# Mask products of a causal and of a local attention stage, in full tiles and in half tiles

## The diff under test

In the causal stage, one mask product of 128 rows for each half a becomes two of 64 rows, on the rows of the half to which the score products of that half belong. The first takes the upper 64 lines of the triangle over all 128 columns, the second the lower 64 lines over the last 64 columns. In the local stage, each of the two mask products of 128 by 128 becomes two of 64 by 64, one for the lower and one for the upper half of the output's partitions. The constants are built accordingly, before the first sequence, and the local stage's PE program gets one separate semaphore increment for each group.

```diff
@@ causal_attention, constants on GpSimd
+            for a in range(2):
+                r = slice(HALF * a, HALF * a + HALF)
+                pool.wait_ge(consts_made, 10 + 2 * a)
+                pool.affine_select(out=mask_half[r, :], in_=mask_half[r, :], compare_op=ALU.is_ge, fill=MASKED, base=0,
+                                   pattern=[[-1, P]], channel_multiplier=1).then_inc(consts_made, 1)
+                pool.affine_select(out=half_of[r, :], in_=half_of[r, :], compare_op=ALU.not_equal, fill=1.0, base=HALF,
+                                   pattern=[[-1, P + HALF]], channel_multiplier=1).then_inc(consts_made, 1)
...
@@ causal_attention, scores
-                for a in range(2):
-                    last = pe.matmul(x[:, a, 0:len(js) * w].rearrange("p (j s) -> p j s", s=w)[:, :, i * P:w], ident_bf[:],
-                                     mask_ts[:].rearrange("p (a c) -> p a c", a=1).to_broadcast([P, len(js), P]),
-                                     start=False, stop=True, skip_group_check=True)
+                for first in (0, HALF):
+                    for a in range(2):
+                        r, n = halves(a), P - first
+                        last = pe.matmul(x[:, a, 0:len(js) * w].rearrange("p (j s) -> p j s", s=w)[:, :, i * P + first:w],
+                                         half_of[r, HALF - first:HALF - first + P],
+                                         mask_half[r, 0:n].rearrange("p (a c) -> p a c", a=1).to_broadcast([HALF, len(js), n]),
+                                         start=False, stop=True, skip_group_check=True)
...
@@ local_layers, constants on GpSimd
-            made(pool.memset(mask_q[LOW, 0, 0:WIN], MASKED))
-            made(pool.tensor_copy(mask_q[LOW, 0, WIN:P], span[LOW, WIN:P]))
-            made(pool.tensor_copy(mask_q[LOW, 1:TT, :], wide(LOW, 0, P, TT - 1)))
-            made(pool.tensor_copy(mask_q[UP, :, :], wide(UP, WIN, SPAN, TT)))
+            made(pool.memset(mask_q[:, 0, 0:WIN], MASKED))
+            for rows, first in ((LOW, 0), (UP, WIN)):
+                made(pool.tensor_copy(mask_q[rows, 0, WIN:P], span[rows, first + WIN:first + P]))
+                made(pool.tensor_copy(mask_q[rows, 1:TT, :], wide(rows, first, first + P, TT - 1)))
...
@@ local_layers, scores
                 x, full = to_fill(pe, "scores", p, l, b)
+                pe.sem_inc(scores_begun, 1)
                 for a in range(2):
-                    pe.matmul(x[:, a, :], ident_bf[:], mask_q[:].rearrange("p i c -> p (i c)"), start=True, stop=True)
+                    r = half_rows(a)
+                    pe.matmul(x[LOW, a, :], ident_bf[r, r], mask_q[r].rearrange("p i c -> p (i c)"), start=True, stop=True)
+                    pe.matmul(x[UP, a, :], ident_bf[r, r], mask_q[r, 1:2, :].to_broadcast([DH, TT, P]), start=True, stop=True)
```

More of the change, by code:

```diff
@@ L306, in causal_attention @@
         sin = sb("sin", [P, TT, QK1])
-        mask_ts = sb("mask_ts", [P, P], BF16)
+        mask_half = sb("mask_half", [P, P], BF16)
+        half_of = sb("half_of", [P, P + HALF], BF16)
         xn = sb("xn", [P, TT, D])
@@ L344, in causal_attention @@
         flow = Banks(PLAN1, bank_of, filled, freed)
-        LOADS, CONSTS_MADE = 16, 12
+        LOADS, CONSTS_MADE = 16, 16
         transfers = lambda b, slot: (b - slot) * 8
@@ L400, in _ @@
         def _(pool):
-            for t, val in [(ident, 0.0), (ident_bf, 0.0), (mask_ts, 0.0), (qpack, 0.0), (kpack, 0.0), (v, 1.0), (idle, 0.0)]:
+            for t, val in [(ident, 0.0), (ident_bf, 0.0), (mask_half, 0.0), (half_of, 0.0), (qpack, 0.0), (kpack, 0.0), (v, 1.0),
+                           (idle, 0.0)]:
                 pool.memset(t[:], val).then_inc(consts_made, 1)
-            pool.wait_ge(consts_made, 7)
+            pool.wait_ge(consts_made, 8)
             for t in (ident, ident_bf):
@@ L406, in _ @@
                                    pattern=[[-1, P]], channel_multiplier=1).then_inc(consts_made, 1)
-            pool.affine_select(out=mask_ts[:], in_=mask_ts[:], compare_op=ALU.is_ge, fill=MASKED, base=0,
-                               pattern=[[-1, P]], channel_multiplier=1).then_inc(consts_made, 1)
+            for a in range(2):
[5 more added lines that the diff above has]
+                                   pattern=[[-1, P + HALF]], channel_multiplier=1).then_inc(consts_made, 1)
+            pool.wait_ge(consts_made, 14)
             for e in range(2):
@@ L860, in local_layers @@
          squared, ss_made, a_made, b_made, c_made, scaled, v_shifted, maxed, exp_made, lengths_limited,
-         length_logs, seeded, var_logs, var_seeded, dve_step) = (
+         length_logs, seeded, var_logs, var_seeded, scores_begun, dve_step) = (
             sem("b_" + n) for n in
@@ L864, in local_layers @@
             squared ss_made a_made b_made c_made scaled v_shifted maxed exp_made lengths_limited
-            length_logs seeded var_logs var_seeded dve_step""".split())
+            length_logs seeded var_logs var_seeded scores_begun dve_step""".split())
         filled = {name: sem(f"b_{name}_filled") for name in bank_of}
@@ L869, in local_layers @@
         ATTN_LOADS, TAB_LOADS, FFN_LOADS = 1, 3, 10
-        CONSTS_MADE = 17
+        CONSTS_MADE = 18
         block = ctx.enter_context(nc.Block())
```

## The program it belongs to

```python
# causal attention: 16 heads of 8, 4 groups of keys
scores = einsum('bhtd,bhsd->bhts', q, k) / scale
scores = where(tril(ones((t, t))), scores, -inf)
attn = einsum('bhts,bhsd->bhtd', softmax(scores), v)
# local attention: 8 heads of 64, windows of 64 tokens and the window before, two layers
sim = einsum('bhwid,bhwjd->bhwij', bq, bk)
mask = (i < j) | (i > j + WINDOW) | (j == -1)
attn = softmax(where(mask, -finfo.max, sim))
out = einsum('bhwij,bhwjd->bhwid', attn, bv)
```

## The kernel as it stood

| what | value |
|---|---|
| time, median of 3 runs | 2346.62 us (2346.45 to 2359.24) |
| the profiled execution: span | 2345.2 us |
| PE (TensorE matmul) busy | 2106.0 us (90%), 19389 instructions |
| PEld (TensorE weight load) busy | 1356.7 us (58%) |
| DVE (VectorE) busy | 1792.4 us (76%) |
| ACT (ScalarE) busy | 1629.6 us (69%) |
| POOL (GpSimd) busy | 1377.0 us (59%) |
| L648, the causal mask products: forms of 128, 256 and 512 columns | 512, 128 and 64 instructions |
| L1278, the local mask products of 512 columns | 129 recorded of 256 |

### Its profile

The page is one execution under the profiler, slowest core; times in us unless marked ns, Lnnn a source line. Parts: engine busy times, 40 slices in busy tenths (PEclk is TensorE's granted clock), DMA queues, the critical chain, the costliest instruction groups (busy, mean ns, idle before and its releaser), DMA issues. The chain is left out here.

```text
span 2345.2 us, 55664 instructions
## 1 busy us (share of the span) xinstructions
PE 2106.0 (90%) x19389; PEld 1356.7 (58%) x19516; DVE 1792.4 (76%) x3455; ACT 1629.6 (69%) x3312; POOL 1377.0 (59%) x2085
## 2 busy tenths in 40 slices
PE   2999999999999368999999999999999999999971
PEld 1555555555555246666666666666666666666641
DVE  2788787787877266888888888886888788787736
ACT  1676576666767346888878878776877787777745
POOL 3587687777876675465564655554564564564403
PEclk8999999999999668999999999999999999999985
DMA  1000001000100101101001010111011001001014
GB/s 35 2 20 24 16 15 29 15 15 15 29 15 10 37 17 47 32 18 33 16 16 32 16 32 16 27 34 31 18 26 26 18 21 31 18 17 34 18 33 112
DMA packets 50491, 59.34 MB, mean 25 GB/s; under 512 B 8144, under 2 KB 43392, under 8 KB 48256
## 3 DMA queue, kind: packets, MB, share of 16 engines
q1 hardware_dynamic: 50304, 56.58, 9.7%
HBM read 17.90 MB, written 8.39 MB: 11 GB/s over the span
## 5 line engine op out<-in xcount | busy, mean ns | idle before, releaser
L974 POOL TENSOR_TENSOR b_part_b<-b_raw,b_tabs 128x256 f32<-128x256 f32 x512 | 431.8, 873 | 326.5 <-ACT b_raw L1033 291.8
L983 POOL TENSOR_TENSOR b_qk<-b_qk,b_part_b 128x1024 f32<-128x1024 f32 x128 | 332.4, 2597 | 282.5 <-DVE b_qk L1133 275.3
L1133 DVE TENSOR_TENSOR b_qk<-b_raw,b_tabs 128x512 f32<-128x512 f32 x256 | 282.2, 1141 | 0.1
L417 POOL TENSOR_TENSOR a_idle<-a_idle 128x1 f32<-128x1 f32 x432 | 83.3, 193 | 232.2 <-ACT a_probs L511 163.4
L1234 PE MATMUL b_work<-b_w_high,b_h_high 128*128 128x512 f32 x384 | 190.6, 496 | 29.6 <-DVE b_h_low L1123 19.0
L468 POOL TENSOR_SCALAR_AFFINE_SELECT a_probs<-a_probs 128x256 f32<-128x256 f32 x512 | 204.5, 411 | 0.0
L579 DVE TENSOR_REDUCE a_qpack<-a_pc 128x2 f32<-128x768 f32 (+1 forms) x128 | 139.4, 1089 | 61.6 <-PE a_pc L648 60.0
L1261 PE MATMUL b_work<-ident,b_qk 128*128 128x128 f32 x1024 | 161.3, 289 | 25.9 <-issue 15.7
L1305 PEld LDWEIGHTS b_work<-b_v_even,b_pT 128*64 128x64 f32 x2048 | 138.5, 139 | 78.4 <-issue 75.8
L679 PE MATMUL a_work<-a_probs,a_v 128*32 128x512 f32 (+3 forms) x2048 | 182.8, 453 | 1.1 <-POOL a_probs L468 0.8
L1060 ACT COPY b_pT<-b_work 128x512 f32<-128x512 f32 x256 | 155.5, 608 | 35.9 <-PE b_work L1295 35.8
(11 more groups left out here) (206 smaller groups left out, 5481.1 us busy)
## 6 DMA issues: line engine op xcount, KB each, us to landing
b_v_even<-b_v SPq DMA_DIRECT2D x32, 528.0 KB, 4.4
b_v_even<-b_v SPq DMA_DIRECT2D x32, 396.0 KB, 5.8
a_x_in<-in_L_attn_x SPq DMA_DIRECT2D x16, 256.0 KB, 3.2
a_x_again<-in_L_attn_x SPq DMA_DIRECT2D x16, 256.0 KB, 3.3
x_scratch<-a_x SPq DMA_DIRECT2D x16, 256.0 KB, 2.4
out<-c_y SPq DMA_DIRECT2D x4, 1024.0 KB, 5.4
b_w_raw<-in_L_ffn_wqkv SPq DMA_DIRECT2D x2, 768.0 KB, 4.4
b_tabs<-tab SPq DMA_DIRECT2D x2, 512.0 KB, 4.1
```

Source lines behind the costliest of these rows:

```text
L974: last = pool.tensor_tensor(part_b[:, x, :].rearrange("p (h d) -> p h d", d=DH)[:, :, lo:lo + DH // 2], raw[:, i % 2, x, :].rearrange("p ( ...
L983: pool.tensor_tensor(qk[:, i], qk[:, i], part_b[:], ALU.add).then_inc(c_made, 1)
L1133: last = dve.tensor_tensor(qk[:, i, x, :].rearrange("p (h d) -> p h d", d=DH), raw[:, i % 2, x, :].rearrange("p (h d) -> p h d", d=DH), ta ...
```

## On the chip

The edit saved 1.2% of the run time.

The kernel with the change takes 2322.1 us (median of 4 runs, 2321.42 to 2322.23) against 2347.36 us, a ratio of 0.988 with a 95% interval of 0.9858 to 0.9903: 25 us faster. (The median of before is that of four runs here, with one run more than in the table ahead of the prediction.)

What follows compares the result with a forecast made beforehand. PE was taken to bound both stages; 36 + 9 + 26 + 3 - 15 = 59 us saved, a third returning as waits, left about 39 us: 2308 us, range 2275 to 2342 us.

Steps and rivals of the forecast that it cites:

- faster by over 1%: Whole kernel: the outcome given chance 0.76, against 0.18 for within 1% and 0.06 for slower by over 1%.
- The price of a change of tile mode: PE's list, both stages: about 0.09 us a change; 400 causal changes vanish for 36 us, 96 local for 9 us.
- The local group: Local stage: four quarter masks pass in the time of one, saving about 0.2 us in 128 groups, 26 us.
- The rival: Increment drains PE in 128 local groups, weight loads hold short masks, causal groups 0.3 us longer: about 2375 us; chance 0.06.
- The loss on short causal masks: Causal stage, 256 groups of 128 columns: four short products at 0.034 to 0.05 us replace two in 0.12, losing 15 us.
- A third of the gain returns as waits: Whole kernel: PE's order interlocks with DVE, ACT and GpSimd, so a third returns and about 39 us remain.

## Review

### Why the prediction was right, and where it was not

The prediction was 2308 us in a range of 2275 to 2342 us, with faster by over 1% as the likely side. It took TensorE for the bound, summed 59 us that would go from the list of products it works through in order, and let a third of them return as waits. The kernel took 2322.1 us against 2347.36 us. Side and range held, though the interval of the ratio ends at 0.9903, just short of 1%; the gain was 25 us, not 39.

The main cause of the gain is the causal stage. Its mask products now run in the tile mode of the scores around them, PE (TensorE's matmuls) changes mode less often, and an undisturbed sequence takes 42.35 us instead of 43.98 us. The local stage begins 30 us earlier, and what follows is 5 us longer than before. With the causal part alone the kernel took 2324.95 us, 22 us less than before, and with the local part alone 2353.98 us, 7 us more.

Point by point:

- **The price of a change of tile mode, 0.09 us, was right.** Two 128-column masks took 0.12 us ahead of a product in their own mode and 0.21 us ahead of another; the four short ones take 0.10 and 0.18 us. Groups that lost two changes became 0.21 us shorter, those that lost one 0.12 us, those that lost none 0.03 us. No run took the modes apart from the length of the masks; these differences do. The Trainium skill ("TensorEngine Tiling (Array Packing)", section "Key Properties") says that a change of tiling mode drains the engine and that different tiles load and multiply in parallel; the trace agrees with both, with these 0.09 us and with four quarter masks that start within 0.01 us.
- **The local group was sized well, a little low.** I had 0.2 us for the masks and 0.07 us on average for the mode; a group became 0.35 us shorter in three cases of four and 0.25 us in the one that loses no change of mode. The rival, in which the separate increment in front drains TensorE and short masks take 0.1 us each, fell: with the increment the masks start 0.15 us after the product before them, and short masks take 0.025 us.
- **The loss on short causal masks had the wrong sign.** The prediction let four short products take 0.14 to 0.20 us instead of the 0.12 us of two long ones, and lost 15 us on 256 groups. They take 0.10 us, a gain of some 5 us. The 64 groups with masks of 256 columns had no term; those with a product in half tiles behind them became 0.26 us shorter, more than their two changes of mode. PE's list in the causal stage became 51.5 us shorter, where 24 us were summed. About half of it came through there: with TensorE's loops written out in both kernels, the causal stage ended 27.4 us earlier. In the profile new waits stand beside it, as PE for GpSimd's selected probabilities, 7.0 us in 16 times instead of 0.8 us in 2.
- **"A third of the gain returns as waits" was too little, and hid where.** PE's list became 93 us shorter in the two stages, not 59 us, and with the loops written out 41.6 us came through: more than half returned. In the local stage PE's list became 41.6 us shorter, and 0.33 us in a sequence, about 11 us in all, came through. Two thirds of the rest end in one wait (0.67 us of 0.97 us in a sequence): PE needs VectorE's residual, and VectorE's start of it did not move (21.23 us after the opening of the sequence, before and after). Three of the four score groups lie ahead of that wait. With quarter masks in the last group alone, the sequence took 41.8 us, as with all four, against 42.12 us before.
- **The step that failed is a term that the sum did not have:** the code of TensorE's loop. The sum gave the added instructions no price beyond their own work. In the kernel before, every second sequence of the causal stage and of the second local layer was 4 to 6 us longer than its neighbours, 48.1 us in all, with TensorE idle while the profile shows nothing that it waited for; the first local layer had no such stall. With the change it had five, 20.0 us, while the others shrank by 6 us. With TensorE's loops written out the stalls went, 46.5 us before and 62.6 us after, and the change was then worth 41.6 us (2301.12 to 2259.55 us). That the 39 us of the prediction lie near these 41.6 us is luck: a saving summed too low (59 for 93 us) met a return taken too low (a third for more than half). The stalls then took 14 us of it by their excess, 16 us by the written-out kernels.

That the stalls are fetches of the loop's code is shown by two things together. Without a backward branch there is no stall. And with the loops the instruction queue moves 9 packets of 16 KB in a pass with a stall and none in a pass without one: before the change it is silent for the 440 us in which the first local layer's loop goes round without a stall, and after the change it moved 40 packets in 390 us there. Packets alone do not stall TensorE: the written-out kernels moved 158 and 165 of them, against 151 and 199 with loops. The Trainium skill's sentence on taken branches ("Runtime: NRT & Kernel Launch", section "Instruction fetch mechanics") fits this, except for its window of two blocks: the first layer's loop, of 1789 recorded instructions, was held whole.

What stays open is when a loop of nearly this length is held. The added instructions are not the only condition: the first local loop with the very code of before stalled once in five passes behind the longer causal code (in the one execution with a trace), and 148 instructions put ahead of the local stage, meant to cure the first layer, left its five stalls in place and made those of the second layer longer, for 2353.01 us.

VectorE's residual stays in its place because the pair of products ahead of it is stretched while GpSimd works: 3.05 us before, 3.37 us after. In 27 sequences of each kernel the first of the pair ends 0.55 us after a GpSimd product's end, whether it began 1.0 or 0.7 us behind that product's start. This is read from the traces; no run moved the GpSimd product.

### What to carry to other kernels

Look for the mode of the products on both sides of a small TensorE product before choosing its shape: here four half-tile masks cost less than two full ones, although there are more of them. Before a gain in an in-order list is multiplied by its count, find the wait behind each place: only what lies behind the last fixed wait of a cycle shortens it. And before instructions are added to a hardware loop, compare odd and even iterations in the profile of before: an idle time with the releaser "issue" at the top of the body, with packets on the instruction queue in the same pass, says that the loop's code is fetched again, and that added instructions can bring this to a loop that had been spared.

### What the runs showed of the hardware that was not expected

- TensorE paid 2 to 6 us at the backward branch of some loops and nothing at that of another of nearly the same length (1793 and 1789 records in a pass, second and first local layer before); writing the loops out made the kernel before 46.5 us faster (2347.63 to 2301.12 us), more than the change itself brought.
- A pass with a stall brings 9 packets of 16 KB on the instruction queue, a pass without one none: the loop of the first local layer ran for 440 us without a packet.
- The stall depends on the place of the code: with the same instructions in the loop, five sequences of the second local layer had 22.4 us of excess, and 39.7 us behind 148 added instructions.
- It can come and go within one loop: with quarter masks in the last group alone, three of five passes in the first layer were long in the profiled execution, and single runs lay between 2333.92 and 2366.38 us.
- Four masks of 64 lines by 128 and by 64 columns in half tiles took 0.10 us in all from start to start, 0.025 us each, less than the 0.034 us that the smallest records of before suggested.
- A VectorE product that begins while GpSimd works on a product of 1024 elements ended 0.55 us after that one, whenever it had begun: 1.91 us before and 2.23 us after the change, against 0.7 us where GpSimd was mostly idle beside it.
